# Relative attention scores: from one f32 product to high and low parts in f32r products, with the constants loaded in order of need

### What does this kernel compute?

```python
q, k, v = x @ Wq + bq, x @ Wk + bk, x @ Wv + bv          # (4 heads, S = 1536, dh = 16)
content  = (q + u_bias) @ k.T                            # (S, S) for each head
position = rel_shift((q + v_bias) @ (pe @ Wpos).T)       # (S, S) for each head
ctx = softmax((content + position) / 8) @ v

def rel_shift(pos_score):
    B, H, S, _ = pos_score.shape
    padded = jnp.pad(pos_score, ((0, 0), (0, 0), (0, 0), (1, 0)))
    padded = padded.reshape(B, H, S + 1, S)
    return padded[:, :, 1:].reshape(B, H, S, S)
```

### What was edited?

- Scores: each bank of 512 columns gets one content product for all its columns, then for each part below and above the diagonal two position products, against the high and the low part of the sinusoid table, all summed in PSUM and all with f32r operands over 128 rows. The content product holds four copies of a head's 16 rows (high and low parts); the two heads share the keys' tile, and each head's query tile (`content_q`) has zeros in the other head's 64 rows.
- `side` has four f32r products in place of two f32 ones, and GpSimd's copy of the bare content queries (`qz`) is gone.
- rel3a and rel3b: weights are repeated by VectorE first, products have 128 output rows, each result is stored rounded (ScalarE) and its low part made by VectorE; GpSimd's two sums for each block become one sum and a difference on VectorE and two copies on ScalarE.
- Start: the first stage waits only for the first columns of the constants, and the sinusoid tables are split there; the rest of the constants lands later, and the experts' weights are split in the routing stage, along with new steps for biases and small tables.

The diff, cut to its core; signal counts, tile declarations and the small steps on biases are left out:

```diff
+EARLY = CONST_AT["w1_0"][1]
+ROT_AT = CONST_AT["rot_c"][1]
...
+content_q = (k_stack[:, 0, :], content_more[:, :])
...
     for u, (hd, q) in enumerate(units_of(kind)):
-        if kind.startswith("attn3"):
-            if u >= 2:
-                pool.wait_ge(*ph.after("side_ready", u - 1))
-            nc.gpsimd.tensor_copy(qz[64:80, u % 2, :], qlo[64:80, hd % 2, q * P:(q + 1) * P])\
-                .then_inc(*ph.mark("queries_alone"))
-            pool.wait_ge(*ph.own("queries_alone"))
         if u >= 1:
...
             s = hd % 2
             cut = min(max(q, lo), hi)
-            parts = [(lo, cut, qlo, klo), (cut, hi, qup, kup)]
-            parts = [(a, b, qq, kk) for a, b, qq, kk in parts if a < b]
-            for a, b, qq, kk in parts:
-                ins = nc.tensor.matmul(bank[:, (a - lo) * P:(b - lo) * P], qq[:, s, qs], kk[:, s, a * P:b * P],
-                                       start=True, stop=True)
+            nc.tensor.matmul(bank[:, 0:(hi - lo) * P], content_q[s][:, qs].bitcast(F32R),
+                             k_stack[:, 1, lo * P:hi * P].bitcast(F32R), start=True, stop=False, skip_group_check=True)
+            for a, b, qq, kk in ((lo, cut, q_stack, klo), (cut, hi, q_more, kup)):
+                for w in range(2 if a < b else 0):
+                    ins = nc.tensor.matmul(bank[:, (a - lo) * P:(b - lo) * P], qq[:, s, qs].bitcast(F32R),
+                                           kk[:, w, a * P:b * P].bitcast(F32R), start=False, stop=(w == 1),
+                                           skip_group_check=True)
...
-        n = min(P + 1, S - q * P)
-        nc.tensor.matmul(ps[:, 7, 0:P], qlo[:, s, qs], klo[:, s, qs], start=True, stop=True)
-        pe.wait_ge(*ph.after("queries_alone", u + 1))
-        nc.tensor.matmul(ps[:, 7, P:P + n], qz[:, u % 2, :], klo[:, s, q * P:q * P + n], start=True, stop=True)\
-            .then_inc(*ph.mark("side_ready"))
+        n = min(P + 2, S - q * P)
+        nc.tensor.matmul(ps[:, 7, 0:P], content_q[s][:, qs].bitcast(F32R), k_stack[:, 1, qs].bitcast(F32R),
+                         start=True, stop=False, skip_group_check=True)
+        for w in range(2):
+            nc.tensor.matmul(ps[:, 7, 0:P], q_stack[:, s, qs].bitcast(F32R), klo[:, w, qs].bitcast(F32R),
+                             start=False, stop=(w == 1), skip_group_check=True)
+        nc.tensor.matmul(ps[:, 7, P:P + n], content_q[s][:, qs].bitcast(F32R),
+                         k_stack[:, 1, q * P:q * P + n].bitcast(F32R), start=True, stop=True,
+                         skip_group_check=True).then_inc(*ph.mark("side_ready"))
...
 @block.sync
 def _(sp):
     half = EXPERT_AT // 2
-    sp.dma_start(cst[:, 0:half], consts[:, 0:half]).then_inc(consts_in, 16)
-    sp.dma_start(cst[:, half:EXPERT_AT], consts[:, half:EXPERT_AT]).then_inc(consts_in, 16)
-    sp.dma_start(experts_in[:, :], consts[:, EXPERT_AT:SETUP_AT]).then_inc(consts_in, 16)
-    sp.dma_start(setup_in[:, 0:CONST_COLS - SETUP_AT], consts[:, SETUP_AT:CONST_COLS]).then_inc(consts_in, 16)
-    sp.dma_start(route_sb[:, :], route).then_inc(route_in, 16)
-    for s in range(2):
-        sp.dma_start(klo[0:D, s, :], pe_low).then_inc(consts_in, 16)
-    sp.dma_start(kup[0:D, 0, :], pe_up).then_inc(consts_in, 16)
-    sp.dma_start(kup[0:D, 1, :], pe_up).then_inc(consts_in, 16)
 
     def load_tokens(b):
         sp.dma_start(xp, patches[bass.ds(b, 1), :, :].rearrange("a p n -> (a p) n")).then_inc(patches_in, 16)
         sp.dma_start(txt_in, txt[bass.ds(b, 1), :, :].rearrange("a (t p) d -> (a p) t d", p=P)).then_inc(patches_in, 16)
+    sp.dma_start(cst[:, 0:EARLY], consts[:, 0:EARLY]).then_inc(first_in, 16)
+    sp.dma_start(setup_in[0:DH, 0:2 * S], consts[0:DH, SETUP_AT:SETUP_AT + 2 * S]).then_inc(first_in, 16)
+    sp.dma_start(setup_in[:, 2 * S:CONST_COLS - SETUP_AT], consts[:, SETUP_AT + 2 * S:CONST_COLS]).then_inc(first_in, 16)
+    load_tokens(0)
+    for part in range(2):
+        sp.dma_start(pe_in[D * part:D * part + D, 0, :], pe_low).then_inc(tables_in, 16)
+        sp.dma_start(pe_in[D * part:D * part + D, 1, :], pe_up).then_inc(tables_in, 16)
+    sp.dma_start(route_sb[:, :], route).then_inc(route_in, 16)
+    sp.dma_start(cst[:, EARLY:half], consts[:, EARLY:half]).then_inc(consts_in, 16)
+    sp.dma_start(cst[:, half:ROT_AT], consts[:, half:ROT_AT]).then_inc(consts_in, 16)
+    for part in range(2):
+        sp.dma_start(cst[D * part:D * part + D, ROT_AT:ROT_AT + 2 * S], consts[0:D, ROT_AT:ROT_AT + 2 * S]).then_inc(consts_in, 16)
+    sp.dma_start(cst[:, ROT_AT + 2 * S:EXPERT_AT], consts[:, ROT_AT + 2 * S:EXPERT_AT]).then_inc(consts_in, 16)
+    sp.dma_start(experts_in[:, :], consts[:, EXPERT_AT:SETUP_AT]).then_inc(consts_in, 16)
 
...
+    sp.wait_ge(route_in, 16)
+    load_experts(0)
     with sp.Fori(0, B - 1) as b:
...
         for half, name in enumerate(("rel3a", "rel3b")):
             ph = Phase(led, name)
-            link = pool_chain(ph, pool)
             if half == 0:
-
-                link(nc.gpsimd.memset(qup[0:D, :, S - 1:S], 0.0))
-                link(nc.gpsimd.memset(qlo[D:P, 1, :], 0.0))
-                nc.gpsimd.memset(qup[D:P, :, :], 0.0).then_inc(*ph.mark("upper_cleared"))
-                pool.wait_ge(*ph.own("upper_cleared"))
+                for rows in (q_more[:, :, S - 1:S], k_stack[D:P, 0, :]):
+                    nc.gpsimd.memset(rows, 0.0).then_inc(*ph.mark("rows_cleared"))
+                    pool.wait_ge(*ph.own("rows_cleared"))
                 norm_pool(ph, pool, 1)
                 norm_pool(ph, pool, 2)
-            for i in range(2 * NB):
-                s, j = i // NB, i % NB
-                c = 512 * j
-                pool.wait_ge(*ph.after("rot_ready", i + 1))
-                link(nc.gpsimd.tensor_tensor(qlo[0:D, s, c:c + 512], rt1[:, i % 2, :], rt2[:, i % 2, :], ALU.add))
-                o = 1 if j == 0 else 0
-                nc.gpsimd.tensor_tensor(qup[0:D, s, c - 1 + o:c + 511], rt1[:, i % 2, o:512], rt2[:, i % 2, o:512],
-                                        ALU.add).then_inc(*ph.mark("rot_used"))
-                pool.wait_ge(*ph.own("rot_used"))
+                pool.wait_ge(*ph.after("xt_copied", NB))
+                nc.gpsimd.memset(content_more[0:D, :], 0.0)
...
+    act.wait_ge(consts_in, CONST_DMAS)
+    nc.scalar.copy(big[D:P, 0:SETUP_AT - EXPERT_AT].bitcast(F32R), experts_in[D:P, :]).then_inc(*ph.mark("rounded"))
     act.wait_ge(*ph.after("exp_in", 3))
     nc.scalar.activation(r0s[:, 3, :], r0s[:, 2, :], ACT.Exp).then_inc(*ph.mark("exp_out"))
+    nc.scalar.copy(experts[0:D, :].bitcast(F32R), experts_in[0:D, :])
...
+            def turned_high(i):
+                s, j = i // NB, i % NB
+                act.wait_ge(*ph.after("sum_ready", i + 1))
+                nc.scalar.copy(q_stack[:, s, 512 * j:512 * (j + 1)].bitcast(F32R), rt1[:, i % 2, :])\
+                    .then_inc(*ph.mark("turned_high"))
+            def moved_up(i):
+                s, j = i // NB, i % NB
+                c, o = 512 * j, 1 if j == 0 else 0
+                act.wait_ge(*ph.after("turned_low", i + 1))
+                nc.scalar.copy(q_more[:, s, c - 1 + o:c + 511].bitcast(F32R), q_stack[:, s, c + o:c + 512])
             for i in range(2 * NB):
-                s, j = i // NB, i % NB
-                hd = 2 * half + s
+                w, j = i // NB, i % NB
                 bank, cols = 4 * (i % 2), slice(512 * j, 512 * (j + 1))
                 act.wait_ge(*ph.after("q_psum", i + 1))
                 if i >= 2:
                     act.wait_ge(*ph.after("rot_psum", i - 1))
+                hd = 2 * half + i // NB
                 nc.scalar.activation(qv[0:DH, i % 2, :], ps[0:DH, bank, :], ACT.Identity,
                                      bias=bias3[0:DH, hd:hd + 1], scale=0.125).then_inc(*ph.mark("qv_ready"))
-                if half == 0 and i == 0:
-                    act.wait_ge(*ph.after("upper_cleared", 1))
-                for content in (qlo, qup):
-                    ins = nc.scalar.activation(content[64:80, s, cols], ps[64:80, bank, :], ACT.Identity,
-                                               bias=bias3[64:80, hd:hd + 1], scale=0.125)
-                ins.then_inc(*ph.mark("content_ready"))
+                act.wait_ge(*ph.after("stack_psum", i + 1))
+                if w == 0:
+                    for s in range(2):
+                        rows = slice(D * s, D * s + D)
+                        ins = nc.scalar.copy(content_q[s][rows, cols].bitcast(F32R), ps[rows, bank + 1, :])
+                else:
+                    ins = nc.scalar.copy(k_stack[:, 1, cols].bitcast(F32R), ps[:, bank + 1, :])
+                ins.then_inc(*ph.mark("high_ready"))
+                if i >= 1:
+                    turned_high(i - 1)
+                if i >= 2:
+                    moved_up(i - 2)
+            turned_high(2 * NB - 1)
+            moved_up(2 * NB - 2)
+            moved_up(2 * NB - 1)
...
             def content(i):
 
                 s, j = i // NB, i % NB
```

(164 more changed lines are left out.)

7 lines of the change are left out of this document (1 added, 6 removed).

### What did one profiled run look like?

One profiled execution on the slowest core, in us unless ns is written; L12 is line 12 of the kernel. 1 busy time (PEld: TensorE's weight loads), 2 busy tenths in 40 slices (PEclk: granted clock), 3 DMA queues, 4 the chain that ended last, 5 costly groups with the idle time before them and its releaser, 6 DMA issues. The chain is left out here.

```text
span 5042.9 us, 72290 instructions
## 1 busy us (share of the span) xinstructions
PE 4042.1 (80%) x27504; PEld 2719.9 (54%) x27504; DVE 2798.8 (56%) x6175; ACT 2275.6 (45%) x3863; POOL 494.7 (10%) x824
## 2 busy tenths in 40 slices
PE   6786866799887865799887876799887875799888
PEld 4664644365556544365556554365556554365556
DVE  4555737455545638355545638455545647455544
ACT  3333558254342558254342548254342459244342
POOL 0000010201100010201100010201100110111100
PEclk9898987899898987899898977899888997899988
DMA  2000000000000000000000000000000000000000
GB/s 89 3 3 17 1 18 1 0 1 1 1 1 5 1 17 1 1 1 1 1 1 5 1 18 1 0 1 1 1 1 5 1 1 1 1 1 1 1 1 4
DMA packets 28325, 26.68 MB, mean 5 GB/s; under 512 B 10550, under 2 KB 26934, under 8 KB 27450
## 3 DMA queue, kind: packets, MB, share of 16 engines
q1 hardware_dynamic: 27962, 21.98, 1.5%
HBM read 20.40 MB, written 1.57 MB: 4 GB/s over the span
## 5 line engine op out<-in xcount | busy, mean ns | idle before, releaser
L720 ACT ACTIVATE big<-ps,negmax 128x1024 f32<-128x1024 f32 (+1 forms) x672 | 600.1, 899 | 267.4 <-DVE negmax L753 267.3
L706 ACT COPY big<-ps 128x512 f32<-128x512 f32 x672 | 394.1, 586 | 491.3 <-PE ps L647 487.9
L753 DVE TENSOR_REDUCE negmax<-ps 128x1 f32<-128x1536 f32 x336 | 590.0, 1758 | 38.8 <-PE ps L623 18.4
L647 PE MATMUL ps<-cst,big 128*128 128x128 f32 x4032 | 500.6, 274 | 30.3 <-ACT big L720 29.7
L647 PEld LDWEIGHTS ps<-cst,big 128*128 128x128 f32 x4032 | 455.0, 141 | 48.5 <-ACT big L720 40.3
L424 PE MATMUL ps<-cst 128*128 128x512 f32 x592 | 307.0, 675 | 126.9 <-DVEq L190 58.2
L437 ACT COPY xt<-ps 64x512 f32<-64x512 f32 x144 | 78.5, 580 | 705.0 <-PE ps L429 704.9
L616 PE MATMUL ps<-kup,qup 128*128 128x512 f32 (+3 forms) x768 | 360.4, 566 | 41.9 <-POOLq L190 41.0
L409 POOL TENSOR_TENSOR st<-st,cst 128x6 f32<-128x6 f32 x104 | 156.8, 1508 | 2175.9 <-DVE st L397 2171.8
L663 PE MATMUL ps<-big,v 128*32 128x128 f32 (+1 forms) x8064 | 321.9, 277 | 8.1 <-DVE ctxt L1261 6.0
L1241 DVE TENSOR_REDUCE row_max<-ps 128x1 f32<-128x512 f32 (+3 forms) x384 | 221.4, 590 | 186.5 <-PE ps L1095 92.3
(11 more groups left out here) (394 smaller groups left out, 7497.1 us busy)
## 6 DMA issues: line engine op xcount, KB each, us to landing
rw<-in_w_route SPq DMA_DIRECT2D x128, 64.5 KB, 1.9
cst<-in_consts SPq DMA_DIRECT2D x1, 2671.0 KB, 14.8
cst<-in_consts SPq DMA_DIRECT2D x1, 2670.5 KB, 9.0
big<-in_consts SPq DMA_DIRECT2D x1, 1872.5 KB, 22.1
out_dram<-res SPq DMA_DIRECT2D x4, 384.0 KB, 2.8
experts_in<-in_consts SPq DMA_DIRECT2D x1, 1360.0 KB, 17.6
qup<-in_patches SPq DMA_DIRECT2D x4, 260.0 KB
klo<-in_pe_low SPq DMA_DIRECT2D x2, 384.0 KB, 23.5
```

The source lines that it names most:

```text
L647: ins = nc.tensor.transpose(turned_bank(kind, u, g)[:, i * P:(i + 1) * P], prob[:, slot_of(kind, u), (4 * g + i) * P:(4 * g + i + 1) * P], ...
L706: copy(pt[:, slot_of(kind, u), g, 0:n], turned_bank(kind, u, g)[:, 0:n]).then_inc(*ph.mark(copier(kind, g)))
L720: nc.scalar.activation(prob[:, slot_of(kind, u), cols], src[:, cols], ACT.Exp, bias=bias, accum_out=part_sum[:, u, k:k + 1]).then_inc(*ph. ...
L753: nc.vector.tensor_reduce(negmax[:, u:u + 1], flat[:, 0:n], AX.X, ALU.max, negate=True)\
```

### How fast was the old version?

| what | value |
|---|---|
| median of three runs | 5041.52 us |
| profiled execution, its own time | 5044.68 us |
| its span in the profile | 5042.9 us |
| PE busy | 4042.1 us (80%) |
| PE weight loads busy | 2719.9 us (54%) |
| DVE busy | 2798.8 us (56%) |
| ACT busy | 2275.6 us (45%) |
| POOL busy | 494.7 us (10%) |

### What was predicted before the run?

The prediction took TensorE's work to bound relative attention. From 5042 us it took 90 for attention and 20 for the start (27 gained, some 7 lost in routing), with preparation stages even: about 4930 us, range 4875 to 4995.

### What happened to the run time?

New time over old: 0.9881, so faster.

The changed kernel takes 4974.55 us (median of four runs, 4970.16 to 4980.88) against 5036.22 us of the kernel before on the same chips: the ratio is 0.9881, with a 95% interval of 0.9861 to 0.9901, so it is faster by 62 us. The forecast was 4930 us with a range of 4875 to 4995: the direction and the range held, and the gain is a little over half of the forecast one (62 of about 110 us).

What follows compares the result with a forecast made beforehand.

Steps and rivals of the forecast that it cites:

- 20 of 110 us: Start and routing: loading first what is needed first gains 27 us, some 7 come back in routing; the sum takes 20.
- 90 us from relative attention: Relative attention: a unit's scores, join and side block get 0.48 us shorter, over 192 units about 90 us.
- 27 from the start: Start: needed constants first, experts' split and most clearing left out; embedding begins at about 26 us instead of 52.98, gaining 27.
- 7 in routing: Routing stage: some 7 us of the gain at the start come back as a loss here.
- nothing from the preparation stages: rel3a and rel3b: GpSimd's lost tail against repeated weights and more VectorE and ScalarE work; even within 2 us, eight times.
- TensorE sets the pace: Relative attention: TensorE busy 49.86 of 50 us, VectorE about 30, ScalarE 26; those two should not take over.
- the 3.63 us: Old attention unit of 5.83 us: scores, join and side block, from context's end to first transpose; all the change touches.
- the new work at 3.15 us: New attention unit: nine widths and join 2.45 us, cut banks about 0.15, side block 0.5 to 0.6; replaces 3.63 us.
- The fear that narrow f32r products cost as much as wide ones: Side block and cut banks: 0.245 us and more each; with preparation stages 8 us longer, 5070 us; slower by over 0.5%: 0.05.
- 0.5 to 0.6: Side block in a unit: four narrow f32r products take 0.5 to 0.6 us, between a quarter and half of full ones.
- The loss of GpSimd's tail: Preparation stages: a gain counted against repeated weights and more VectorE and ScalarE work, even within 2 us each.

### Why was the prediction right about the direction and nearly twice too high on the gain?

**The main cause of the measured 62 us is the start and the loads, not the relative attention.** With the order of loads alone the old kernel became 61 us faster (ratio 0.9880, 0.9856 to 0.9904); with the new attention and preparation stages alone and the old loads it became only 10 us faster (0.9979, 0.9962 to 0.9996), and the new order of loads on top of that brought 45 of 55 us. The prediction gave the loads 20 of 110 us. The new attention by itself, 0.2% faster, would not have borne out a forecast of over 0.5%: that the direction and the range held is partly luck, above all of the expert weights' fetch, which no term of the sum held. Without its 19.5 us the time would have been about 4994 us, at the edge of the range of 4875 to 4995.

**The prediction's sum was 90 us from relative attention, 27 from the start less 7 in routing, and nothing from the preparation stages.** Term by term, from the lengths of the stages in the two traces:

- *Relative attention, 90 us forecast, 70 us measured.* The step that failed was "TensorE sets the pace", read from 49.86 busy of 50 us. VectorE's maximum (1.76 us) and its copy (0.68 us) released the second bank of scores 1.14 us after the first one's start, both before the change and after it (1.13 us), so the first bank's saving became wait. The sign stood in the trace before: the second bank's weight load had been idle 0.84 us, ended by VectorE's copy. When ScalarE did that copy, the old kernel's two relative attentions went from 1175.6 to 1124.6 us and the changed kernel's from 1105.6 to 1036.0; the difference between the products is then 89 us, the forecast 90. The changed kernel with that one edit took 4901.8 us (ratio 0.9710). That the 90 us fit so well is in part luck: the prediction took the 3.63 us from the first score to the first transpose in the old unit as work, though some 0.3 us of it were the wait (the old unit took 5.83 us, and 5.55 with ScalarE's copy), and put the new work at 3.15 us, where without the wait it took 2.83 (1043.72 to 1046.55). Two errors of 0.3 us cancelled.
- *Narrow products.* The fear that narrow f32r products cost as much as wide ones did not come true: the side block's four take 0.40 us (1048.43 to 1048.83), where 0.5 to 0.6 was allowed. That is hardly less than the 0.44 us of the two f32 products before (four issues, 1062.81 to 1063.25), so the side block gained next to nothing.
- *The preparation stages, "even", in fact 17 us longer (rel3a -3.1, rel3b +20.5).* The loss of GpSimd's tail was counted, and so was more work on VectorE (in rel3b 23.3 of 32.4 us, before 15.5 of 27.4). Not counted was TensorE's clock: in the changed kernel the granted clock falls to half (1.2 GHz) within 0.3 us of the end of each relative attention, for 6.8 us behind the first and 3.4 to 13.7 us behind the second; in the trace before the change none of the eight attentions had a fall within 15 us of its end. Four extra f32 products, their results unused, in TensorE's last waits held the clock through rel3b, and rel3b came down by 10.8 us. The other 9.7 us over four samples are there at full clock; they stay with the repeated weights (TensorE starts 1.3 us after the stage opens) and the longer chain of VectorE and ScalarE, not told apart.
- *The stage behind attention, not in the sum at all, 13.7 us longer.* This stage was not changed. The clock at its start is the cause, since with the four extra products it takes 184.9 us, as before the change (185.7), though its clock still falls later on.
- *The start, 27 us forecast, 29.7 measured; routing 7, measured 5.9.* Work begins at 8.45 us in place of 32.15, and the embedding's first copy at 24.14 in place of 52.98. This term held.
- *The fetch of expert weights, missed.* The diff also moves the 32 transfers of the first sample's expert weights ahead of the first loop. Their issue took 25.5 us (449.82 to 475.33), and behind routing every engine waited for the end of it (VectorE was idle for 18.78 us); now it runs under the first sample's work, and the stage behind routing is 19.5 us shorter. The prediction read that line of the diff only as an order of loads.

Together: the forecast sum was a gain of 110 us, and the two profiled executions show 74. Attention fell short by 20 us, the preparation stages took 17, the stage behind attention 14, stages not touched 8; the start and the fetch gave 23 us more than forecast (19.5 of them the fetch): 110 - 59 + 23 = 74. The medians are 62 us apart; single runs of one kernel spread by 4 to 32 us.

**What stays open.** Why the clock falls after the f32r attention and not after the f32 one was not settled. The waits in the last two units are of the same length in both kernels (1.25, 0.41, 0.49 and 0.41 us in the changed one, 1.27, 0.41, 0.49 and 0.40 before). What changed is what runs ahead of them: 48.7 busy us of 50 in place of 49.9, and f32r products in place of f32. The Trainium skill, page "TensorE: Matmul & The Clock Gate", section "What's actually happening", says that the clock is set by how busy the engine has been recently; the traces agree as far as they go, since filling the last waits held the clock. The kind of product does not decide it alone. With ScalarE making VectorE's copy, the f32r kernel had TensorE busy for 50.00 of 50 us; its clock fell 1.9 us after the end of each first attention and 5.0 us after each second one, for 3.4 us, and the stage behind took 184.9 us as before the change. And f32 attention was not free of such a fall: it came 4.6 us behind all four second attentions when ScalarE made the copy there, and 5.0 us behind two of the four in the old kernel with the new loads. But moving the copy moves the last waits too (0.65 and 0.65 us in place of the 1.25), so the busy share was not tested by itself.

Nor was it shown why the new attention with the old loads, 30 us shorter in the stages that the change touches, had 22 us more in stages that it leaves alone; without them the attention's share would be nearer to the loads'. They can be as long without the new attention: in the eight traces their sum lies between 2646 us (before) and 2671, and it was 2670 in the old kernel with the new loads. The last experts layer alone took 550.0 us before, 554.8 changed, and 562.5 both in the kernel with extra products and in the changed one with ScalarE's copy. In these last two, all stages but the attentions and the ones right behind them were together 17 and 19 us longer than in the changed kernel, which ate part of what was won.

### What carries over to other kernels?

A busy share near 100% of TensorE does not prove that its work sets the pace: look in a unit for a weight load whose idle time another engine ended, and ask whether the saved work stands before or behind that wait. Check, too, that the price of an instruction read from a merged row holds no wait. Follow what a change does to the stretch behind it: here TensorE entered the next stage at half clock, and that took back 24 of the 70 us won in attention. And read the moved lines of a diff for the time in which transfers are issued: here a queue that issued 32 transfers in front of a common wait cost 19 us.

### What did the runs show of the hardware?

- An f32r product of 512 columns took 0.23 us from start to start at full clock (three in 0.69 us), where an f32 one came as two issues of 0.43 us each. Three f32r products in place of one f32 product (0.69 us for 0.86) are a gain of a fifth here, no more. With 128 columns the f32r products took 0.10 us each.
- At the granted clock of 0.5 the same f32 issue of 512 columns took 0.86 us in rel3b (two from 1096.46 to 1098.17). The clock had two values in all these traces, 1.0 and 0.5. In both traces of the changed kernel it fell within 0.3 us of the end of all eight f32r attentions, and in seven of eight with the old loads; in none of the 24 f32 attentions on record did it fall within 4 us of the end.
- One queue took 25.5 us to issue 32 transfers of 64.5 KB whose source is chosen by a value read from memory, 0.8 us each, where a plain one at the start took 0.34 to 0.65 us. Issued at the start of the changed kernel, right behind the other loads, the same 32 took 35.55 us.
